# The ten pieces of one stage moved behind the fifth group of the first convolution

**Trace summary.** The page is one execution under the profiler, slowest core; times in us unless marked ns, Lnnn a source line. Parts: engine busy times, 40 slices in busy tenths (PEclk is TensorE's granted clock), DMA queues, the critical chain, the costliest instruction groups (busy, mean ns, idle before and its releaser), DMA issues.

```text
span 6246.9 us, 164652 instructions
## 1 busy us (share of the span) xinstructions
PE 4902.2 (78%) x62816; PEld 3305.9 (53%) x62816; DVE 3144.4 (50%) x3931; ACT 2831.7 (45%) x5378; POOL 1030.5 (16%) x1574
## 2 busy tenths in 40 slices
PE   5688888978888897888888887788888788785463
PEld 2236474645646465564646546464554646455352
DVE  3316356554545655464464546545454565545445
ACT  3465544544445454544545454454444445452120
POOL 2002011211112121111211111121111112111232
PEclk9899998988889998988989888898898889887675
DMA  9646677868788786878868687886869778687957
GB/s 230 204 116 211 163 217 196 219 199 221 220 213 228 194 215 200 222 229 210 228 186 216 202 214 219 214 228 180 225 206 228 221 199 220 197 209 185 220 136 194
DMA packets 1033287, 1285.69 MB, mean 206 GB/s; under 512 B 670749, under 2 KB 865736, under 8 KB 1001885
## 3 DMA queue, kind: packets, MB, share of 16 engines
q1 hardware_dynamic: 899468, 723.43, 47.9%
q0 software_dynamic: 64304, 410.01, 21.1%
q10 hardware_dynamic: 69026, 146.11, 8.6%
HBM read 950.16 MB, written 456.70 MB: 225 GB/s over the span
## 4 chain that ended last, share of the span: by engine, by line
PE 34%; DMA 23%; SPq 21%; issue 9%; DVE 8%; ACT 2%; ACTq 1%; POOL 1%; DVEq 0%; POOLq 0%
SPq L485 12%; PE psA L1011 9%; PE psA L1012 9%; DMA X<-nat_d 6%; DMA out_dram<-RX 6%; DMA RX<-in_x_dram 5%; PE psC L1074 4%; SPq L535 4%; PE psA L947 3%; PE psB L1042 3%; SPq L436 3%; PE psB L1021 2%; PE psB L1053 2%; DVE MM L1299 2%; PE psB L956 2%
## 5 line engine op out<-in xcount | busy, mean ns | idle before, releaser
L1074 PE MATMUL psC<-RX 61*60 61x120 f32 (+7 forms) x49152 | 1538.6, 273 | 327.9 <-issue 154.7
L1074 PEld LDWEIGHTS psC<-RX 61*60 61x60 f32 x49152 | 1462.0, 137 | 404.4 <-issue 398.3
L864 ACT ACTIVATE L<-psC 124x120 f32 (+4 forms) x2048 | 393.9, 284 | 1119.9 <-PE psC L1074 1084.6
L1011 PE MATMUL psA<-X,RX 128*128 128x240 f32 x1280 | 640.1, 589 | 126.0 <-ACT RX L829 125.0
L671 POOL COPY RX<-RX 64x720 f32<-64x720 f32 x512 | 416.4, 816 | 1828.5 <-DMA RX<-w_d 1825.2
L1042 PE MATMUL psB<-ident,L 124*128 124x124 f32 x2160 | 413.4, 334 | 323.8 <-DVE RX L1383 283.2
L834 ACT ACTIVATE X<-psA,bias 128x246 f32<-128x246 f32 x1024 | 636.9, 735 | 56.6 <-issue 30.5
L1299 DVE TENSOR_REDUCE MM<-L 124x135 f32<-124x2160 f32 (+1 forms) x192 | 535.3, 2843 | 243.9 <-ACT L L864 243.9
L1012 PE MATMUL psA<-X,RX 128*128 128x240 f32 x1280 | 632.4, 583 | 0.0
L1383 DVE TENSOR_TENSOR RX<-psB,RX 128x360 f32<-128x360 f32 (+7 forms) x1200 | 366.4, 352 | 475.2 <-DMA RX<-in_x_dram 247.3
L854 ACT ACTIVATE RX<-L 128x1080 f32 (+1 forms) x256 | 541.0, 2121 | 131.0 <-DMA L<-strip_d 131.0
(11 more groups left out here) (122 smaller groups left out, 4969.7 us busy)
## 6 DMA issues: line engine op xcount, KB each, us to landing
RX<-in_x_dram POOLq DMA_DIRECT2D x48, 2560.0 KB, 16.4
RX<-w_d ACTq DMA_DIRECT2D x512, 180.0 KB, 4.4
RX<-in_x_dram SPq DMA_DIRECT2D x128, 720.0 KB, 10.3
out_dram<-RX SPq DMA_DIRECT2D x128, 720.0 KB, 10.3
nat_d<-X SPq DMA_DIRECT2D x320, 280.0 KB
L<-strip_d SPq DMA_DIRECT2D x192, 405.0 KB, 12.4
strip_d<-nat_d SPq DMA_DIRECT2D x48, 1440.0 KB
RX<-nat_d POOLq DMA_DIRECT2D x130, 400.0 KB, 6.7
```

The costliest lines, as they stand in the source:

```text
L864: ins = nc.scalar.activation(dst[:, 0:NU2 - par, 15 * r:15 * r + nq, par, :], src[:, par:BR:2, :, :], ACT.Identity)
L1011: nc.tensor.matmul(o[:, :, 0:T1], w[:, ch, 96:224], rhs, start=True, stop=False, skip_group_check=True)
L1074: ins = nc.tensor.matmul(o[:, :, 0:kk, a:b], w2t[2 * q + p][rows, ch, z:z + PB], src[rows, 2 * p + ch, 0:nf, 3 * cg + dc:3 * cg + dc + kk, ...
```

**Timings so far.**

- median of three runs: 6257.3 us
- the profiled execution, its own time: 6248.61 us
- its span: 6246.9 us
- TensorE busy (matmul): 4902.2 us, 78%
- VectorE busy: 3144.4 us, 50%
- ScalarE busy: 2831.7 us, 45%
- mean DMA rate: 206 GB/s
- chain that ended last: PE 34%, DMA 23%, SyncE queue 21%, issue 9%, VectorE 8%
- VectorE's add of the second half (L1383), idle before it: 475.2 us, of which x loads end 247.3 us

**Reference program.**

```python
x_proj = jnp.einsum('bchw,oc->bohw', x, proj_w)                   # 128 -> 64 channels
att1 = _route(x_proj, att1_w, att1_b, [dw1_w3, dw1_w5], [dw1_b3, dw1_b5], 1)
att2 = _route(att1, att2_w, att2_b, [dw2_w7, dw2_w9, dw2_w11], [dw2_b7, dw2_b9, dw2_b11], 3)
out = jnp.concatenate([att1, att2], axis=1)
att = jnp.concatenate([out.mean(axis=1, keepdims=True), out.max(axis=1, keepdims=True)], axis=1)
att = conv_7x7(att, sp_w)
att = jax.nn.sigmoid(att + sp_b[None, :, None, None])
return out * (att[:, 0:1] + att[:, 1:2]) + x
```

**Patch.** Only the table changes. The pieces 6 to 8 of the first half stood behind groups 0, 1 and 3; they now stand behind groups 4, 5 and 6, each behind the second-half piece of that group. Piece 9 moves from group 5 to 7, and pieces 10 to 15 from groups 7 to 12 to groups 8 to 13. The gate and the five second-half pieces keep their groups 1 to 6. The loads and stores follow their pieces. Turn 16, which has no first convolution, walks the same table.

```diff
--- before.py
+++ after.py
@@ -61,9 +61,9 @@
 EARLY = 6
 
 
-AFTER = {0: (("f1", 6),), 1: (("gt", 0), ("f1", 7)), 2: (("f2", 0),), 3: (("f2", 1), ("f1", 8)),
-         4: (("f2", 2),), 5: (("f2", 3), ("f1", 9)), 6: (("f2", 4),), 7: (("f1", 10),), 8: (("f1", 11),),
-         9: (("f1", 12),), 10: (("f1", 13),), 11: (("f1", 14),), 12: (("f1", 15),), 13: (), 14: (), 15: ()}
+AFTER = {0: (), 1: (("gt", 0),), 2: (("f2", 0),), 3: (("f2", 1),), 4: (("f2", 2), ("f1", 6)), 5: (("f2", 3), ("f1", 7)),
+         6: (("f2", 4), ("f1", 8)), 7: (("f1", 9),), 8: (("f1", 10),), 9: (("f1", 11),), 10: (("f1", 12),),
+         11: (("f1", 13),), 12: (("f1", 14),), 13: (("f1", 15),), 14: (), 15: ()}
 
 AFTER_LAST = {0: (("gt", 0), ("f1", 0), ("f2", 0)), 1: (("f1", 1), ("f1", 2), ("f2", 1)), 2: (("f1", 3), ("f1", 4), ("f2", 2)),
               3: (("f1", 5), ("f1", 6), ("f2", 3)), 4: (("f1", 7), ("f1", 8), ("f2", 4))}
```

**Forecast.** TensorE was taken to set the first convolution's pace, with stalls waiting for x. A gain of 26 to 52 us over 13 turns, less 8 us in turn 16, was summed to 33 us: 6224 us, between 6186 and 6262.

**Outcome.** Change in run time: +0.58%.

The changed kernel takes 6284.09 us (median of 9 runs, 6260.34 to 6314.95) against 6250.97 us for the kernel before beside it (9 runs, 6225.81 to 6264.0). The ratio is 1.0058 with an interval of 1.0032 to 1.0084: slower by 0.6%.

What follows compares the result with a forecast made beforehand.

Steps and rivals of the forecast that it cites:

- the net gain of a turn: First convolution: second-half gains less the cost of pieces behind it, 2 to 4 us in each of 13 turns.
- the strongest way to the other side: Late piece loads stall VectorE, holding TensorE 3 us more a turn than gained; 6295 us; slower by over 0.3%: chance 0.13.
- the second half starts earlier by 3 to 4 us: First convolution: with two first-half pieces and their VectorE adds gone before it, second-half pieces 0 and 1 start 3 to 4 us earlier.
- the store and the reload of a second-half buffer get shorter by 2 to 3 us: x chain: moving the transfers of pieces 7 to 9 away from it shortens its two transfers by 2 to 3 us.
- two more pieces behind the second half cost 2 to 3 us: On TensorE, nine first-half pieces instead of seven behind the fourth second-half piece give 2 to 3 us back.
- turn 16 loses 8 us: Turn 16, without a convolution to hide under: fewer pieces fill the waits for x, 8 us lost once.
- the exchange the forecast weighed: First convolution: earlier second half and shorter x transfers against more first-half pieces behind it, net 2 to 4 us a turn.

**Why the prediction was wrong.**

The prediction was 6224 us, faster by 33 us; the kernel became slower by 33 us (interval 20 to 52). The cause is that the loads for the first-half pieces are issued later, and TensorE ends up waiting for those pieces. The step that failed is the net gain of a turn: the sum held what the second half gains and what pieces behind it cost on TensorE, and put late loads at nothing.

"The stage" is the first convolution of a turn on TensorE, "at" counts from its start, and stage figures are means of 13 turns of one profiled execution of each kernel. It took 159.7 us before and 163.2 after. The profiled execution after was a slow one of its nine, so its stages may overstate: 13 times 3.5 us is 45 us, where the medians differ by 33. A load is that of a first-half piece's share of the first convolution's output (400 KB), issued from the GpSimd queue. Step by step:

**The main cause, which the sum left out.** The loads of the first half's pieces are now late, and the stage is 3.5 us longer for it. Pieces 6 to 8 used to be done by 48 us into the stage, so the loads of pieces 9 to 11 were issued at 10, 26 and 50 us, with groups to spare. A load is issued only when the piece three places earlier has been added, and with the first add moved to 65 us the loads of pieces 9 to 11 go out at 67, 79 and 99 us. From piece 12 on, the wait in the GpSimd queue for another piece's store to land, up to 10 us, is what holds each longest. VectorE waited 408.6 us for these loads over the run instead of 245.5. TensorE's transposes of first-half pieces waited 27.7 us for VectorE's adds of such pieces in the 13 stages, instead of 0.9, nearly all of it (23.8) at piece 13. That is 2.1 us of a stage. With nothing changed but that each of those loads is issued ahead of the wait for the store and of the wait for the add, the changed kernel's stage went from 163.2 to 159.7 us and its time to 6243.11 us, level with the kernel before (6245.37); the same reordering in the kernel before left its stage at 160.2 us and its time at 6238.24. Of the 3.5 us given back, 2.4 are stalls of TensorE (22.8 to 20.4 us a stage, counting those over 0.15 us), 0.7 its first-half transposes, fewer of which run at the lower clock, and 0.3 the convolution's matmuls. Which of the two waits counts for how much was not tried. The prediction had named this mechanism as the strongest way to the other side, with 3 us a turn and 6295 us (measured 6284.09), and gave slower a chance of 13%. Its size was nearly right; its place outside the sum was not. A hint stood in VectorE's timeline of the kernel before: in one turn it already waited 6.01, 8.76 and 3.42 us for these loads, which cost TensorE next to nothing while the pieces had slack.

**That the second half starts earlier by 3 to 4 us: about two thirds of it.** VectorE's first add starts 2.3 us earlier (23.3 instead of 25.6). The gate's transposes start at 14.0 in both kernels: with piece 6 gone VectorE waits 7.7 us for the gate's load, so nothing was won ahead of it.

**That the store and the reload of a second-half buffer get shorter by 2 to 3 us: more than that in one buffer, nothing in the other, and then lost.** The second-half pieces are 0 to 4 here, in two buffers in turn. From the end of piece 1 to the start of piece 3 it took 32.7 us before and 28.3 us after, and piece 3 starts 6.4 us earlier. From the end of piece 0 to the start of piece 2 it took 23.5 and 24.0 us, so piece 2 starts only 1.5 us earlier. But the chain has a third link that the sum left out. Piece 4 reuses piece 2's buffer; its x was loaded from 79.5 to 88.3 before and from 75.2 to 88.5 after, 13.2 us instead of 8.8 for the same bytes. It took 13.1 and 13.3 us in the two other kernels in which pieces 6 to 8 stand behind groups 4 to 6, and 8.8 and 9.2 in the two in which they do not; so it goes with the transfers of those pieces beside it. VectorE waits 9.6 us there instead of 4.8, and the second half ends only 1.4 us earlier (95.1 instead of 96.5). The Trainium skill, "DMA: Bandwidth & Descriptors", section "Issuing engines are not separate DMA queues", says that transfers issued by SyncE, ScalarE and GpSimd run on the same 16 engines and interleave. This case agrees: that x is issued by SyncE, and took 4.4 us longer to land when the transfers of the first-half pieces, issued by GpSimd, moved beside it.

**That two more pieces behind the second half cost 2 to 3 us: nearly right.** With the loads issued early in both kernels, the change ends the second half 2.4 us earlier (94.9 instead of 97.2) and the stage 0.5 us earlier (159.7 instead of 160.2): 1.9 us are given back. So the exchange the forecast weighed is worth 0.5 us a stage, not 2 to 4, and by medians it does not show (6243.11 and 6238.24 us).

**That turn 16 loses 8 us: mis-sized.** Between the last two second convolutions, where it lies, it took 202.0 us before and 202.9 after. The sum itself is a little off too: the middle of 26 to 52 us less 8 is 31 us, where it has 33.

**What part of the change does it.** With only pieces 9 to 15 moved and 6 to 8 left where they were, the kernel took 6208.82 us and the stage 157.2 us, faster than before. With 6 to 8 moved and 10 to 15 left, it took 6353.95 us and the stage 169.6 us. The early pieces' place is what feeds the later ones: they start the chain of loads in a stretch in which nothing waits for it. Each piece's add sets when TensorE may go on: piece 15 is added at 149.6 us in the second of these kernels with three groups still to come, at 150.3 after the change with two. The gain of 2.5 us a stage in the first was not expected in that size. The fifth second-half piece starts 2.2 us earlier there, with no first-half piece right behind the fourth, and TensorE's stalls inside the stage fell from 20.6 to 18.7 us; why they fell by that much was not tried.

**What to carry to other kernels.**

Work that looks like filler may be what starts a chain of buffers: before moving it later, list the loads that its end releases and ask when each will be issued and beside what. In a queue that is walked in order, a load that needs only a free input buffer must not stand behind a wait for a store; here the place of such a load in the queue, ahead of the waits for a store and an add or behind them, was worth 3.5 us in each stage, all that the move of the work had cost. In the kernel before the same order was worth nothing, so a wait that costs nothing now can be what the next change pays for. And follow a ring of buffers to its last user: a gain of 6.4 us at the fourth second-half piece was 1.4 us at the end of the fifth.

The Trainium skill, "Perfetto Trace Analysis", section "DMA Optimizations", says that with loops or control flow it may make sense to give inputs to one issuing engine and outputs to another, "to allow more dynamic spread". No run here split them so; that a load placed behind waits for a store and an add costs is what the kernel with its loads moved ahead shows, with 311 us fewer waits on VectorE (408.6 to 97.4).

**What the runs showed of the hardware that was not expected.**

The load of 400 KB for one piece landed 4.3 us after its issue at 26 us into the stage, 13.5 us after it at 87 us, and 5.9 us after it at 129 us (means of 13 turns, kernel before). Bytes and queue are the same; what differs is what else moves (224, 245 and 122 GB/s in the first 65, the next 66 and the last 32 us of the stage, in one turn), though no run varied that alone. A landing time read from one stretch thus says little about another, and the median of 6.7 us that the profile's page has for this load fits neither end.

A lower granted clock does not slow all of TensorE's work alike. In the 13 stages of the kernel before, the transposes of a first-half piece start 69 ns apart where the profile has the clock at 1.0 (2.4 GHz) and 133 ns apart at 0.5 (1.2 GHz), and those of a second-half piece 106 and 207 ns. The matmuls of the convolution start 405 ns apart at both (medians). After the change the mean clock in the last 36 us of that stage was 0.91, and that cost mainly where transposes stood in it: the ten transposes of a piece took 1.59 us at 0.5, behind a stall of 3.30 us, and 0.87 us at 1.0. A stall does not always bring this: in the kernel with only the early pieces moved, the ten behind a stall of 2.51 us ran at 1.0 and took 1.05 us.
